# A recommender kernel on one core: VectorE's work on the picked tables and on V cut into pieces

## The chip, the cores and the metric

One Trainium2 chip, one of its cores. The metric is the device time of one execution in microseconds (us). Three timed runs of the kernel before gave 289.67, 287.50 and 286.51 us, a median of 287.5 us. One more execution was profiled. In this text PE is the matrix engine (TensorE), DVE is VectorE, ACT is ScalarE, POOL is GpSimd and SP is SyncE, as the rows name them; ns are nanoseconds.

## The reference, cut to what matters

```python
e = stack([tbl_f[ids[:, f]] for f in range(26)], axis=1)        # (1024, 26, 32)
x1 = einsum('bik,bjk,hij->bhk', e, e, W1) + b1                   # (1024, 128, 32)
x2 = einsum('bik,bjk,hij->bhk', x1, e, W2) + b2                  # (1024, 128, 32)
z = concat([x1, x2], axis=1).sum(-1)                             # (1024, 256)
h = relu(concat([z, dense_ctx], axis=1) @ W_top1 + b_top1)       # (1024, 512)
h = relu(h @ W_top2 + b_top2)                                    # (1024, 256)
y = h @ W_top3                                                   # (1024, 1)
```

Twenty-six embedding tables are read by row numbers, two layers of products of three fields are formed and summed over the 32 places of an embedding, and a small network follows. All inputs are float32.

## The kernel before, in words

**Tiles and fields.** The 1024 rows of the batch are eight tiles of 128. Because the sum over the 32 places is taken at the end, the sum of x2 is a cubic form in the 26 fields. Its coefficients, a matrix V of 128 rows and 30 blocks of 128 columns (16 in chunk 0, 14 in chunk 1), are computed once from W1 and W2. For each tile PE then makes T, the sums of products of three fields (`make_t`, L853), and multiplies it with V (`make_z`, L872), and the small network follows (`mlp`, L892 to L908, and `top3`, L918).

**Where the embeddings come from.** POOL fetches one field of one tile by one indirect DMA: L398 for the first six fields of tile 0, and L383 for all others. Six fields have small tables (1000 rows, laid out as eight slices of 128 with 32 values each). In tile 0 they are fetched like the others; in tiles 1 to 7 they are picked by PE with products of one-hot matrices (`pick`, L832). So POOL issues 6 + 20 indirect DMAs for tile 0 and 20 for each later tile. After the first four of tile 1 stand six more, L414, which fetch the parts of V from a scratch tensor in HBM (udram) into `other`. POOL's program is in this order, with nothing else in it: tile 0, four fields of tile 1, waits for udram's writes (L409) and for two passes of picking (L411), the six of L414, the other 16 fields of tile 1, then tiles 2 to 7 in a loop. Before each tile of that loop it waits for the tile's row numbers and for `emb_ready` of the tile two ahead.

**DVE's order of work.** DVE has one program too. It makes one-hot matrices (`make_hots`, L458, whose second input is in PSUM), then splits the picked tables into three bfloat16 parts (L467 to L473): a cast of `flat` into `parts[:, :, 0, :]`, a subtraction of that part from `flat`, a cast, a subtraction and a cast, each over all 48 x 32 = 1536 values of a partition. Between two of them it waits on the semaphore `table_step`, which the one ahead has raised. `table` is the front of V's memory; ACT later writes V over it. Small preparations follow (L476 to L522), the first third of tile 0 (`first_tile`: `turn`, L535, then `products`, L557 to L587), `split_dense` (L497, L499), `add_parts` (L485), the rest of tile 0, and one more `make_hots`. Then comes V (L621 to L632): for each of the two chunks V += `other[c][0]`, V += `other[c][1]` and V *= `mult`, each over the whole chunk (2048 values of a partition in chunk 0, 1792 in chunk 1), and each waiting on `v_step` for the one ahead. `v_ready` is raised after each chunk; `make_z` waits for it, and SP waits for the second before it loads the row numbers of the later tiles. Tile 1 and the later tiles follow (`tile`).

**Who waits for a tile.** `turn` waits for the fetched rows of a group of fields (in three groups, of 7, 9 and 4 fetched fields), `products` for `turn` and for PE's use of the tile before (`half_used`), ACT's `fill_mov` (L664) for `turn`, and `make_t` for both. PE works through `pick` (three passes for tiles 1 to 4, three for tiles 5 to 7), `make_t`, `make_z` and `mlp` in the order of its program.

Of the kernel before, what the change touches and what calls it, by code (L numbers as in the profile page):

```python
# [12 lines left out]
ALU = mybir.AluOpType  # L13
# [7 lines left out]
H = 128  # L21
# [10 lines left out]
NPICK = len(PICKED)  # L32
SLICES = 8
# [3 lines left out]
PAIR = 2  # L37
# [47 lines left out]
TC1 = T0N  # L85
TCOLS = 32
TONE = (16, TC1 + 10)


ORDER = list(range(3, F)) + list(range(3))  # L90
VN = (16, 14)
V0 = (0, 16)
# [79 lines left out]
def build(nc, io, tables, out):  # L172
    with ExitStack() as ctx:
        def sb(name, shape, dt=F32):
            return ctx.enter_context(nc.sbuf_tensor(name, shape, dt))
# [13 lines left out]
        V = sb("V", [P, VB * H])  # L189
# [7 lines left out]
        parts = sb("parts", [P, NPICK * SLICES, 3, K], BF16)  # L197
# [28 lines left out]
        other = [[x[:, t * n * H:(t + 1) * n * H] for t in range(2)] for x, n in zip((t_flat[1], scratch), VN)]  # L226
# [10 lines left out]
        small = columns(small_all, SMALL) | columns(top_all, TOP) | columns(dense_all, DENSE)  # L237
# [30 lines left out]
        table_step = sem("table_step")  # L268
# [34 lines left out]
        v_step = sem("v_step")  # L303
        v_ready = sem("v_ready")
# [119 lines left out]
        def _(dve):  # L424
# [20 lines left out]
            def make_hots(i):  # L445


                late = i >= PASSES // 2
                n = len(LATER if late else FIRST) * P
                shape = [P, SLICES, n // 2, 2]  # L450
                two = cps[:, 0:SLICES].bitcast(F16).rearrange("p (s t) -> p s t", t=2).unsqueeze(2).to_broadcast(shape)
                for f in range(i % 3 * PAIR, (i % 3 + 1) * PAIR):
                    if late:
                        dve.wait_ge(late_cast, 1)
                    else:
                        dve.wait_ge(spread_free, f + 1)
                    ids = ids16[:, f * n:(f + 1) * n].rearrange("p (m t) -> p m t", t=2).unsqueeze(1).to_broadcast(shape)
                    nc.vector.tensor_tensor(slots[late][f].rearrange("p s (m t) -> p s m t", t=2), ids, two,  # L458
                                            ALU.is_equal).then_inc(hot_ready, 1)
# [4 lines left out]

            dve.wait_ge(table_loaded, 16)
            flat = table.rearrange("p (f k) -> p f k", k=K)
            for k in range(3):  # L467
                last = nc.vector.tensor_copy(parts[:, :, k, :], flat)
                last.then_inc(table_step, 1)
                if k < 2:  # L470
                    dve.wait_ge(table_step, 2 * k + 2)
                    nc.vector.tensor_tensor(flat, flat, parts[:, :, k, :], ALU.subtract).then_inc(table_step, 1)
                    dve.wait_ge(table_step, 2 * k + 3)  # L473

            dve.wait_ge(small_loaded, 16)
            nc.vector.tensor_tensor(small["w1a"], small["w1a"], small["w1b"], ALU.add).then_inc(w1r_ready, 1)  # L476
# [32 lines left out]
            for c in range(3):  # L509
                chunk = small["z1a"][:, c * H:(c + 1) * H]  # L510
                last = nc.vector.tensor_scalar(chunk, chunk, small["zmult"][:, c:c + 1], None, ALU.mult)
# [8 lines left out]
            for n in range(2):  # L520
                nc.vector.memset(prod[n][:, :, PAD0:SINGLE0], 0.0)
                last = nc.vector.memset(prod[n][:, :, NS - 1:NS], 1.0)  # L522
# [95 lines left out]

            dve.wait_ge(pre_free, PRE)
            make_hots(2)  # L620
            for c in range(2):  # L621
                n = VROWS[c]
                v = V[0:n, V0[c] * H:(V0[c] + VN[c]) * H]
                v3 = v.rearrange("r (j h) -> r j h", h=H)
                m = small["mult"][0:n, V0[c]:V0[c] + VN[c]].unsqueeze(2).to_broadcast([n, VN[c], H])
                for t in range(2):
                    for k, (chunk, *_) in enumerate(VPARTS):
                        if chunk == c:
                            dve.wait_ge(v_gathered[2 * k + t], 16)
                    nc.vector.tensor_tensor(v, v, other[c][t][0:n, :], ALU.add).then_inc(v_step, 1)  # L630
                    dve.wait_ge(v_step, 2 * c + t + 1)
                nc.vector.tensor_tensor(v3, v3, m, ALU.mult).then_inc(v_ready, 1)  # L632
            add_parts(2)
            dve.wait_ge(pick_rows, 3)
            picked_rows(1, 1)
# [6 lines left out]
            for i in range(PASSES // 2, PASSES):  # L642
                n = i - PASSES // 2 + 1
# [152 lines left out]
        def _(pe):  # L796
# [11 lines left out]
            n = 0  # L808
# [11 lines left out]
            def pick(i):  # L820


                late = i >= PASSES // 2
                pe.wait_ge(table_step, 6)
                pe.wait_ge(hot_ready, (i + 1) * PAIR)
                if i > 0:
                    pe.wait_ge(pick_rows, i)
                for t in range(len(LATER if late else FIRST)):
                    for f in range(PAIR):
                        field, at = i % 3 * PAIR + f, (t % 2 * PAIR + f) * 3 * K  # L830
                        for s in range(SLICES):
                            last = nc.tensor.matmul(  # L832
                                pick_banks[t // 2][:, at:at + 3 * K], slots[late][field][:, s, t * P:(t + 1) * P],
                                parts[:, field * SLICES + s, :, :], start=(s == 0), stop=(s == SLICES - 1))
                last.then_inc(pick_full, 1)
# [89 lines left out]
            for c, b, nb in VSTEPS:  # L925
                bk = n % 4
                pe.wait_ge(pre_free, n - 3)
                if (c, b) == (1, 11):
# [3 lines left out]
                    last = nc.tensor.matmul(tps[bk][LOW:P, 0:nb * H], lhs, w2[:, 14 * H:17 * H], start=True, stop=True)  # L932
# [27 lines left out]
            with pe.Fori(2, TILES // 2) as it:  # L960
                for par in range(2):
                    n = 2 * it + par
# [73 lines left out]
```

## Time and profile before

| what | value |
|---|---|
| timed runs | 289.67, 287.50, 286.51 us; median 287.5 us |
| the profiled execution's own time | 284.16 us |
| its span in the profile | 282.3 us |
| around the span | 1.9 us |
| mean granted clock of PE | 0.939 of full speed |
| busy: PE, PE weight loads, DVE, ACT, POOL | 247.0, 226.3, 162.7, 185.8, 196.1 us |

The span is the time from the first to the last instruction of the profiled execution; an engine's busy time counts its instructions, not its waits nor the issuing of DMAs. For an indirect DMA of POOL the busy time is the work of writing its descriptors; the transfer follows it.

### The profile page before, as it was taken

To read this page: it belongs to the slowest core of one execution; us is meant where nothing else is said; L and a number is where in the kernel's file an instruction comes from. 1 tells how busy PE (TensorE), PEld (TensorE's weight loads), DVE (VectorE), ACT (ScalarE), POOL (GpSimd) and SP (SyncE) were. 2 spreads that over 40 slices of the span, in tenths; PEclk is the share of its full clock that TensorE was granted. 3 is DMA by queue.
4 is the path that set the end of the run, shared out by engine and by line. 5 is a ranking of instruction groups with operands and counts; after the bars stand their busy time and mean duration, and the time that the engine had idled before them with its cause. 6 is when DMAs were issued, how large, how long until landed. Compare 5 with 4: busy or idle time off the path is not lost.

```text
span 282.3 us, 6318 instructions
## 1 busy us (share of the span) xinstructions
PE 247.0 (87%) x2282; PEld 226.3 (80%) x2282; DVE 162.7 (58%) x530; ACT 185.8 (66%) x562; POOL 196.1 (69%) x176
## 2 busy tenths in 40 slices
PE   3799971999775999899989996999699879999996
PEld 1345651999665999799989996999698879999895
DVE  4997974999758219947584654435443544381000
ACT  4865541993427765789388937992898278949913
POOL 5787877788878778877877777778777777740000
PEclk9999977599986899999999997999999959999999
DMA  5977885860500011000101110010101000100000
GB/s 168 386 200 171 195 180 178 300 267 9 196 16 13 12 22 23 14 16 14 27 14 16 21 19 16 14 26 17 16 12 31 12 12 14 24 15 1 0 17 1
DMA packets 19796, 19.10 MB, mean 68 GB/s; under 512 B 4810, under 2 KB 18134, under 8 KB 19261
## 3 DMA queue, kind: packets, MB, share of 16 engines
q1 hardware_dynamic: 13755, 12.13, 15.4%
q0 software_dynamic: 6016, 6.66, 9.7%
q8 instruction: 14, 0.23, 0.3%
q14 instruction: 9, 0.07, 0.1%
q10 hardware_dynamic: 2, 0.00, 0.0%
HBM read 13.32 MB, written 4.52 MB: 63 GB/s over the span
## 4 chain that ended last, share of the span: by engine, by line
POOL 51%; PE 26%; issue 16%; DMA 3%; ACT 2%; SPq 1%; POOLq 0%; DVE 0%; ACTq 0%
POOL rows L383 49%; PE tps L853 9%; PE tps L816 7%; PE zps L872 5%; DMA weights<-in_w 2%; PE tps L935 1%; POOL scratch L414 1%; PE tps L899 1%; ACT mov L664 1%; DMA rows<-in_tbl,idx 1%; POOL T L414 1%; PE mps L908 1%; PE tps L918 1%; PE wps L832 0%; PE mps L832 0%
## 5 line engine op out<-in xcount | busy, mean ns | idle before, releaser
L383 POOL DMA_INDIRECT rows<-in_tbl,idx x160 | 183.5, 1147 | 48.8 <-issue 48.5
L853 PE MATMUL tps<-mov,prod 128*121 128x108 f32 (+1 forms) x1024 | 104.7, 267 | 21.9 <-ACT mov L664 21.9
L853 PEld LDWEIGHTS tps<-mov,prod 128*121 128x121 f32 (+1 forms) x1024 | 103.4, 182 | 23.4 <-ACT mov L664 14.7
L664 ACT COPY mov<-emb 32x256 f32<-32x256 f32 (+1 forms) x128 | 50.4, 394 | 33.0 <-DVE emb L535 31.6
L872 PE MATMUL zps<-T,V 121*128 121x128 f32 (+1 forms) x480 | 55.6, 277 | 0.8 <-issue 0.8
L872 PEld LDWEIGHTS zps<-T,V 121*128 121x128 f32 (+1 forms) x480 | 54.2, 192 | 2.2 <-issue 2.2
L557 DVE TENSOR_TENSOR prod<-emb 128x480 f32<-128x480 f32 (+2 forms) x80 | 39.0, 520 | 0.0
L535 DVE STREAM_TRANSPOSE emb<-rows 128x416 f32<-128x416 f32 (+2 forms) x24 | 16.1, 672 | 37.2 <-DMA rows<-in_tbl,idx 37.2
L689 ACT COPY T<-tps 121x272 f32<-121x272 f32 x64 | 24.6, 385 | 5.8 <-PE tps L853 4.4
L565 DVE TENSOR_TENSOR prod<-emb 128x32 f32<-128x32 f32 (+3 forms) x192 | 26.6, 195 | 0.0
L693 ACT COPY T<-tps 64x224 f32<-64x224 f32 x64 | 21.6, 337 | 3.7 <-PE tps L853 2.3
L580 DVE TENSOR_TENSOR prod<-emb 128x208 f32<-128x208 f32 (+2 forms) x48 | 14.3, 299 | 11.1 <-PE tps L853 9.8
L686 ACT COPY singles<-tps 13x208 f32<-13x208 f32 x64 | 20.0, 324 | 0.8
L816 PE MATMUL tps<-weights 128*128 128x512 f32 (+3 forms) x48 | 18.5, 548 | 2.2 <-DMA weights<-in_w 2.2
L816 PEld LDWEIGHTS tps<-weights 128*128 128x128 f32 (+1 forms) x48 | 8.4, 192 | 13.0 <-issue 13.0
L690 ACT COPY T<-tps 64x160 f32<-64x160 f32 x64 | 18.3, 286 | 0.0
L899 PE MATMUL tps<-z,top 128*128 128x128 f32 x128 | 17.0, 291 | 0.0
L908 PE MATMUL mps<-h,top 128*128 128x128 f32 x128 | 16.8, 284 | 0.0
L713 ACT ACTIVATE z<-zps,cin_bk 128x128 f32<-128x128 f32 x8 | 2.9, 367 | 21.0 <-PE zps L872 21.0
L899 PEld LDWEIGHTS tps<-z,top 128*128 128x128 f32 x128 | 16.5, 208 | 0.0
L759 ACT COPY scratch<-tps 128x512 f32<-128x512 f32 (+3 forms) x24 | 11.4, 509 | 6.6 <-PE tps L816 4.5
L908 PEld LDWEIGHTS mps<-h,top 128*128 128x128 f32 x128 | 15.7, 190 | 0.0
(81 smaller groups left out, 220.5 us busy)
## 6 DMA issues: line engine op xcount, KB each, us to landing
udram<-scratch SPq DMA_DIRECT2D x22, 169.0 KB
rows<-in_tbl,idx POOLq DMA_INDIRECT x166, 2.4
weights<-in_w SPq DMA_DIRECT2D x2, 832.0 KB, 7.9
scratch<-in_pids SPq DMA_DIRECT2D x1, 1152.0 KB, 6.0
top<-in_top SPq DMA_DIRECT2D x1, 1028.0 KB, 7.7
dense<-in_dense SPq DMA_DIRECT2D x1, 770.0 KB, 10.2
V<-in_picked SPq DMA_DIRECT2D x1, 768.0 KB, 7.7
small<-in_small SPq DMA_DIRECT2D x1, 657.5 KB, 10.2
```

What stands on the lines that cost most here:

```text
L383: nc.gpsimd.indirect_dma_start(out=rows[par][:, f * K:(f + 1) * K], out_offset=None, in_=tables[FIELDS[f]], in_offset=bass.IndirectOffsetO ...
L557: return nc.vector.tensor_tensor(q[:, :, row:row + np_ * width].rearrange("p u (a b) -> p u a b", b=width)[:, :, :, b0:b0 + nq], e[:, :, p ...
L565: nc.vector.tensor_tensor(q[:, :, row:row + w], e[:, :, p0 + p:p0 + p + 1].to_broadcast([P, U_HALF, w]), e[:, :, p0 + p + 1:p0 + np_], ALU ...
L664: last = nc.scalar.copy(mov[h][g * K:(g + 1) * K, :, g, 1 + f0:1 + f1], emb[par][g * K:(g + 1) * K, h * U_HALF:(h + 1) * U_HALF, f0:f1])
L686: nc.scalar.copy(x, full[LOW:LOW + HALF, 1:1 + HALF, :, :]).then_inc(tps_free[bank], 1)
L689: nc.scalar.copy(into(T[par][0:RN[0], 0:T0N, :]), full[0:RN[0], 10:, :, :])
L693: nc.scalar.copy(into(T[par][LOW:P, TC1:TC1 + T1N, :]), full[0:LOW, 4:, :, :])
L816: nc.tensor.matmul(tps[n % 4][0:r1 - r0, 0:nq * H], w1f[:, g * HALF * F + r0:g * HALF * F + r1], w2[:, first:first + nq * H], start=True, ...
L853: last = nc.tensor.matmul(tps[bk][0:RN[c], v * w:(v + 1) * w], prod[h][:, u, R0[c]:R0[c] + RN[c]], mov[h][:, u, :, M0[c]:M0[c] + MN[c]], s ...
L872: last = nc.tensor.matmul(zps[:, 0:P], V[0:rn, v:v + H], T[par][0:rn, c * TC1 + b, :], start=(c == 0 and b == 0), stop=(c == 1 and b == VN ...
L899: last = nc.tensor.matmul(tps[s][:, 0:P], small["top1"][:, k * N1 + s * P:k * N1 + (s + 1) * P], z[:, k, :], start=False, stop=(k == 0))
L908: last = nc.tensor.matmul(mps[:, m * P:(m + 1) * P], small["top2"][:, w:w + P], h1[:, k, :], start=(k == 0), stop=(k == 3))
```

## The change

The three casts and two subtractions of the picked tables are each made in three pieces of 16 x 32 = 512 values of a partition. The pieces of one step are issued one after the other, and each piece waits only for the same piece of the step ahead, three instructions back: 15 instructions instead of 5. V's additions and products are made in pieces of four blocks (512 values): four pieces for a chunk's step, the last one of chunk 1 having two blocks (256 values), each waiting only for the same piece of the step ahead: 24 instructions instead of 6. `v_ready` is raised by the last product of a chunk. PE's wait for the split tables counts 16 steps instead of 6. Nothing else is changed.

```diff
+PIECE = 4
...
             flat = table.rearrange("p (f k) -> p f k", k=K)
+            cuts = [(f * SLICES, (f + PAIR) * SLICES) for f in range(0, NPICK, PAIR)]
             for k in range(3):
-                last = nc.vector.tensor_copy(parts[:, :, k, :], flat)
-                last.then_inc(table_step, 1)
+                for n, (a, b) in enumerate(cuts):
+                    if k > 0:
+                        dve.wait_ge(table_step, 2 * k * len(cuts) - len(cuts) + n + 2)
+                    nc.vector.tensor_copy(parts[:, a:b, k, :], flat[:, a:b, :]).then_inc(table_step, 1)
                 if k < 2:
-                    dve.wait_ge(table_step, 2 * k + 2)
-                    nc.vector.tensor_tensor(flat, flat, parts[:, :, k, :], ALU.subtract).then_inc(table_step, 1)
-                    dve.wait_ge(table_step, 2 * k + 3)
+                    for n, (a, b) in enumerate(cuts):
+                        dve.wait_ge(table_step, 2 * k * len(cuts) + n + 2)
+                        nc.vector.tensor_tensor(flat[:, a:b, :], flat[:, a:b, :], parts[:, a:b, k, :], ALU.subtract
+                                                ).then_inc(table_step, 1)
...
+            step = 0
             for c in range(2):
                 n = VROWS[c]
-                v = V[0:n, V0[c] * H:(V0[c] + VN[c]) * H]
-                v3 = v.rearrange("r (j h) -> r j h", h=H)
-                m = small["mult"][0:n, V0[c]:V0[c] + VN[c]].unsqueeze(2).to_broadcast([n, VN[c], H])
+                pieces = [(b, min(b + PIECE, VN[c])) for b in range(0, VN[c], PIECE)]
                 for t in range(2):
                     for k, (chunk, *_) in enumerate(VPARTS):
                         if chunk == c:
                             dve.wait_ge(v_gathered[2 * k + t], 16)
-                    nc.vector.tensor_tensor(v, v, other[c][t][0:n, :], ALU.add).then_inc(v_step, 1)
-                    dve.wait_ge(v_step, 2 * c + t + 1)
-                nc.vector.tensor_tensor(v3, v3, m, ALU.mult).then_inc(v_ready, 1)
+                    for b0, b1 in pieces:
+                        v = V[0:n, (V0[c] + b0) * H:(V0[c] + b1) * H]
+                        if t > 0:
+                            dve.wait_ge(v_step, step - len(pieces) + 1)
+                        nc.vector.tensor_tensor(v, v, other[c][t][0:n, b0 * H:b1 * H], ALU.add).then_inc(v_step, 1)
+                        step += 1
+                for k, (b0, b1) in enumerate(pieces):
+                    v3 = V[0:n, (V0[c] + b0) * H:(V0[c] + b1) * H].rearrange("r (j h) -> r j h", h=H)
+                    m = small["mult"][0:n, V0[c] + b0:V0[c] + b1].unsqueeze(2).to_broadcast([n, b1 - b0, H])
+                    dve.wait_ge(v_step, step - len(pieces) + k + 1)
+                    last = nc.vector.tensor_tensor(v3, v3, m, ALU.mult)
+                last.then_inc(v_ready, 1)
...
-                pe.wait_ge(table_step, 6)
+                pe.wait_ge(table_step, 1 + 5 * NPICK // PAIR)
```

## Rows read from the trace of the kernel before

**Rows 1.** The page's chain of work that ended last, shares of the span by engine

```profile
POOL 51%; PE 26%; issue 16%; DMA 3%; ACT 2%; SPq 1%; POOLq 0%; DVE 0%; ACTq 0%
```

**Rows 2.** Waits of POOL's L383: total us, times, longest us

```profile
POOL rows L383 <- issue: 48.5, 159, 0.3
```

**Rows 3.** The instructions of line L383: duration ns min/median/max, first and last start

```profile
L383 POOL DMA_INDIRECT rows<-in_tbl,idx x160: 940/944/2897, 11.1 to 249.6; - x160
```

**Rows 4.** The chain, in order of time, from 215 us on: start us, us, what

```profile
222.96 2.68 DMA rows<-in_tbl,idx
...
227.94 14.49 PE tps L853 x128
```

**Rows 5.** Timeline of POOL around the casts: start us, us, line, [idle before]

```profile
14.83 1.52 POOL L383 DMA_INDIRECT rows<-in_tbl,idx  x1 [0.30 <-issue]
16.65 2.48 POOL L383 DMA_INDIRECT rows<-in_tbl,idx  x1 [0.30 <-issue]
...
23.72 0.94 POOL L383 DMA_INDIRECT rows<-in_tbl,idx  x1 [0.30 <-issue]
```

**Rows 6.** Timeline of DVE at the casts and subtractions

```profile
15.27 0.95 DVE L468 CAST parts<-V 128x1536 bf16<-128x1536 f32 x1
16.26 1.76 DVE L472 TENSOR_TENSOR V<-V,parts 128x1536 f32<-128x1536 f32 x1
...
20.84 0.96 DVE L468 CAST parts<-V 128x1536 bf16<-128x1536 f32 x1
21.72 0.42 DVE L476 TENSOR_TENSOR small<-small 128x256 f32<-128x256 f32 x1
```

**Rows 7.** Timeline of POOL around V's additions and products

```profile
57.46 1.91 POOL L383 DMA_INDIRECT rows<-in_tbl,idx  x1 [0.30 <-issue]
...
61.99 2.02 POOL L383 DMA_INDIRECT rows<-in_tbl,idx  x1 [0.30 <-issue]
...
70.37 0.94 POOL L383 DMA_INDIRECT rows<-in_tbl,idx  x1 [0.30 <-issue]
```

**Rows 8.** Timeline of DVE at V's additions and products

```profile
56.27 4.61 DVE L630 TENSOR_TENSOR V<-V,T 128x2048 f32<-128x2048 f32 x2
60.91 2.29 DVE L632 TENSOR_TENSOR V<-V,small 128x2048 f32<-128x2048 f32 x1
63.12 4.08 DVE L630 TENSOR_TENSOR V<-V,scratch 128x1792 f32<-128x1792 f32 x2
...
69.17 0.55 DVE L485 TENSOR_REDUCE prow<-wps 128x128 f32<-128x384 f32 x1
```

**Rows 9.** Timeline of DVE in tile 1's first products

```profile
72.73 1.13 DVE L557 TENSOR_TENSOR prod<-emb 128x480 f32<-128x480 f32 x2
73.78 0.28 DVE L565 TENSOR_TENSOR prod<-emb 128x32 f32<-128x32 f32 x2
...
74.91 1.14 DVE L557 TENSOR_TENSOR prod<-emb 128x480 f32<-128x480 f32 x2
75.96 0.30 DVE L565 TENSOR_TENSOR prod<-emb 128x32 f32<-128x32 f32 x2
80.12 0.70 DVE L535 STREAM_TRANSPOSE emb<-rows 128x288 f32<-128x288 f32 x1 [3.86 <-DMA rows<-in_tbl,idx]
```

**Rows 10.** Timeline of POOL beside those products

```profile
72.86 1.33 POOL L383 DMA_INDIRECT rows<-in_tbl,idx  x1 [0.30 <-issue]
74.50 2.50 POOL L383 DMA_INDIRECT rows<-in_tbl,idx  x1 [0.31 <-issue]
```

**Rows 11.** The chain before 60 us: POOL's sequencer at L411, and the first L414

```profile
43.68 0.04 POOLq L411
...
48.37 0.99 POOL T L414
```

**Rows 12.** Timeline of PE from 48 us on: the pass of L872 for tile 0, and L853 for tile 1

```profile
67.30 6.93 PE L872 MATMUL zps<-T,V 121*128 121x128 f32 x60
...
87.60 14.68 PE L853 MATMUL tps<-mov,prod 128*121 128x108 f32 x128 [4.93 <-ACT mov L664]
```

## The prediction, made before the changed kernel ran

> **What bounds the kernel now.** I read the page's chain first, because it says whose work the end follows from: half of the span lies on POOL, and DVE, the engine that the change edits, has none of it [rows 1]. The reader should ask at once how an edit of DVE can move the end. The waits of POOL come next [rows 2]: in 159 of its 160 DMAs of L383 nothing is waited for but the issue, 0.3 us each. POOL is a stream without a hole. Its grid is 0.94 us for writing one DMA's descriptors and 0.30 us between two, 1.25 us in all. The third view is the spread of one DMA [rows 3]: the median is 0.944 us, the longest 2.897. What exceeds 0.94 is time lost in the stream. Last comes the end of the chain [rows 4]: tile 6's last fetch lands at 225.6, PE starts that tile's products at 227.94, and from there PE's program runs to the end of the span at 282.3 without another fetch in the chain. So whatever POOL loses or wins before 222.96 moves the end by as much, as long as nothing else is late.
>
> Where the stream loses is seen by laying POOL's timeline over DVE's. At the casts and subtractions four DMAs take from 14.83 to 23.72, 8.89 us where four of the grid take 5.00: 3.9 us lost [rows 5, 6]. At V six DMAs take from 57.46 to 70.37, 12.91 us instead of 7.50: 5.4 us lost [rows 7, 8]. These two places, 9.3 us, are all that the change can touch on the chain.
>
> The mechanism can be read from the ends. The DMA that starts at 61.99 ends at 64.01, 0.81 us after the product of V ended (60.91 + 2.29 = 63.20) [rows 7, 8]. The one that starts at 14.83 ends at 16.35, 0.13 after the first cast (15.27 + 0.95 = 16.22); the one at 16.65 ends at 19.13, past the subtraction's end at 18.02 by 1.11, which is one more cast and 0.12 [rows 5, 6]. I take it that the DMA needs something early that DVE holds in an instruction with two SBUF inputs, and something late that a float32 cast holds.
>
> **The change on DVE itself.** An instruction behind a wait on its predecessor costs a fixed part: two additions of 2048 take 4.64 us from 56.27 to 60.91, 2.32 each, and three steps of 1792 from 63.12 to 69.17 take 2.02 each; 0.30 us for 256 values is somewhat over 1.04 ns a value, which leaves some 0.19 of 2.32 [rows 8]. Without a wait, the two rectangles of L557 (3 x 10 x 16 = 480 values, and 5 x 5 x 16 = 400) take 1.05 us from 72.73 to 73.78, so 0.13 for two, 0.07 each [rows 9]. A piece of 512 is thus 0.53 + 0.07 = 0.60 us, one of 256 is 0.34. Its wait is for an instruction three back, raised more than 1 us before (for casts, 0.7 us), so I take it as met. V: chunk 0 has 12 pieces, 7.2 us; chunk 1 has 9 of 512 and 3 of 256, 6.4 us; together 13.6 instead of 12.9 (56.27 to 69.17), so +0.7 us. The last cast went from 20.84 to 21.72 without a wait behind it, 0.88 us for 1536 values; in pieces (0.88 - 0.07)/3 + 0.07 = 0.34 us each, 1.03 for three, and three pieces of subtraction take 1.81. The five steps are 3 x 1.03 + 2 x 1.81 = 6.7 us instead of 6.45 (15.27 to 21.72) [rows 6]: +0.3. If the waits were not met, 28 added instructions at 0.12 more would add 3.4 us in all.
>
> This is not on the chain. DVE waits 3.86 us at 80.12 for tile 1's second group [rows 9]. PE reaches `make_z` at 67.30, when chunk 0 is ready (63.5 instead of 63.2), and gets to chunk 1 after 16 of 30 blocks, at about 71.0, when that is ready too (about 70.0) [rows 8, 12]. SP's load of the late row numbers goes 0.7 us later and is needed only after tile 1's products. Counted: 0. If the cover goes, it is at most these 0.7 us.
>
> **The change on POOL.** This is where the sum is. In the V run a DMA's early need comes about 0.1 us after its start and is met when the piece then running ends; after that it takes 0.82 us, then 0.30 to the next start and 0.1 to the next need: 1.22 us after an end. Pieces end each 0.60 us, so the second end after (1.20) is just missed or just caught, and the wait alternates between nearly 0 and 0.58. I take 0.37 us for each DMA, between these. Over 13.6 us, less the first one's lead, 8 DMAs are made in place of six, with 8 x 0.37 = 3.0 us lost instead of 5.4: -2.4 us. The bounds: every need is met at once (-5.4), or each waits a full 0.58, seven of them, 4.1 lost (-1.3). Beyond that lies the case in which DVE hands over without letting POOL in, the first rival below.
>
> In the cast run a need meets a piece of 0.60 or 0.34 us instead of 1.76 us. The late need may still meet casts in a row, 1.03 us long, as before (0.96). Five DMAs at 0.5 us each lose 2.5 instead of 3.9: -1.4 us. Bounds: 5 x 0.2 (-2.9), or 4 x 1.0 (0).
>
> What is late next? The six DMAs of L414 wait for udram's writes and for picking; POOL's sequencer passes that at 43.68, and the first L414 runs at 48.37 [rows 11]. Up to 4.7 us of earlier arrival is free. Tile 1 has 4.93 us of PE idle ahead of L853 [rows 12] and 3.86 + 0.7 us of room on DVE [rows 9], so a gain at V up to about 4 us goes through; above it DVE's own work binds tile 1. The later tiles take it over unchanged.
>
> Sum: -2.4 - 1.4 + 0 = -3.8 us. The profiled execution would go from 284.16 to 280.4. It was quicker than the median of the timed runs by 3.3 us, so on that median the forecast is 287.5 - 3.8 = 283.7 us.
>
> A page bears on this: by the Trainium skill, "SBUF — State Buffer", section "Who interferes with whom", an instruction of VectorE with two SBUF inputs, or in a 2-port mode, and one of GpSimd share a pair of ports, and the first to start holds it for its whole instruction. The trace agrees for the large ones, with 0.81 us from the end of DVE's instruction to the DMA's [rows 7, 8]. By that rule a wait ends with the instruction that it met, so it is at most 0.6 us here, and the sum lies between the two bounds above. But one row speaks against it: the DMA at 74.50 took 2.50 us, although DVE's instructions there were all under 0.7 us [rows 9, 10].
>
> **The rivals.** *A: POOL isn't let in between pieces.* Today each wait on `v_step` leaves a hole of some 0.03 us between two instructions. The pieces leave none: the next is already begun when one ends. The DMA at 72.86 got through at the end of the first L557 (1.33 us, 0.39 lost). The next, at 74.50, ended at 77.00; less 0.82 that is 76.18, past the ends of both L557 and at the end of the run (75.96 + 0.30) [rows 9, 10]. So in a run without holes one DMA may wait for all that is left of it. For it speaks that row and the 2.897 maximum [rows 3]; against it that the other was let in, and that at 63.12 DVE began before 63.20 and POOL still got in [rows 7, 8]. The price, in V's run of 24 pieces: if the third or fourth DMA is caught, three pass in 3.75 us and 13.6 - 3.75 - 1.0 = 8.9 us are lost instead of 5.4, +3.5. The cast run is 6.7 us long: caught early, it loses 5 us instead of 3.9, +1.1; in half of the cases, +0.5. Time: 287.5 + 4.0 = 291.5 us. It decides once the two places lose more than 9.3 us together.
>
> *B: nothing that can be told.* Some handovers let POOL in and some don't, and the mean loss comes out between 6.5 and 12 us for both places, or the later tiles lose in their own product runs (elsewhere 160 x (1.147 - 0.944) = 32 us are lost in all of L383, by the page's mean) what was won. Time: 287.3 us.
>
> *C: all needs are met at once.* -5.4 - 2.9 = -8.3, cut to about -6.5 where DVE binds tile 1. Time: 281.0 us. The near tie of 1.20 and 1.22 us speaks against it.
>
> **How the numbers follow.** Forecast 283.7 with a chance of 0.39, A 0.27, B 0.25, C 0.09. One per cent is 2.9 us, which is about what a measurement of this kernel can tell from no change. The forecast's own range runs from -1.3 to -6.5 (281.0 to 286.2); about 0.3 of its 0.39 lies below -2.9, and with C and a part of B that makes faster 0.43. B and the rest of the forecast make the same 0.31, A 0.26. The range for 8 in 10 goes from 281.0 (C's value) to 291.5 (A's).
>
> **What would show it.** Right: in the profile after, the DMAs beside the pieces take under 1.6 us each, eight instead of six fall into V's run, POOL still waits for nothing, tile 1 starts on PE about 3.8 us earlier with a shorter idle ahead of it. DVE's V run is 13.6 us long. Wrong: a DMA of 3 us or more beside the pieces (A), V's run over 14.5 us (the waits three back are not met), or an end that doesn't follow POOL's stream.

## The result and the profile after

The changed kernel took 274.68, 277.39, 279.54 and 292.75 us, a median of 278.5 us against 287.0 us for the kernel before in the same comparison; the ratio is 0.968 (95% interval 0.961 to 0.975). By the ratio that is 9.1 us less (by the medians 8.5), where 3.8 us less was forecast, and 278.5 us is below the stated range. All ratios here leave out executions that stand apart from the others, as the 292.75, and so are not the quotients of the medians. That execution was not profiled; two like it were, and come back below.

The profiled execution took 274.68 us, with a span of 272.8 us (before: 282.3). The page of the changed kernel, its chain by engine and its costliest group:

```profile
POOL 50%; PE 18%; issue 16%; DMA 8%; DVE 4%; SPq 1%; ACT 1%; POOLq 1%
...
L385 POOL DMA_INDIRECT rows<-in_tbl,idx x160 | 173.0, 1081 | 48.8 <-issue 48.5
```

The chain is still POOL's [rows 1]. A mean of 1081 ns instead of 1147 over 160 DMAs is 10.6 us less in the stream. DVE is in the chain now, with 4%, through V's run. The path is in the chain, in order of time:

```profile
66.13 0.36 SPq L358
...
67.05 5.51 DMA idx<-in_ids
```

SP waits for the end of V's run (66.10), issues the load of the late row numbers, and behind it the one of tile 2's row numbers, which lands at 72.56. POOL's first fetch of tile 2 starts at 74.05. From the passing of such a wait to the DMA behind it POOL takes 0.76 us elsewhere (44.75 to 45.51), so this path came with some 0.7 us to spare. It matters again in e13 and e15.

POOL's timeline of the changed kernel beside the casts (start us, us, line, [idle before]):

```profile
14.70 0.98 POOL L385 DMA_INDIRECT rows<-in_tbl,idx  x1 [0.30 <-issue]
15.98 1.06 POOL L385 DMA_INDIRECT rows<-in_tbl,idx  x1 [0.30 <-issue]
17.35 0.94 POOL L385 DMA_INDIRECT rows<-in_tbl,idx  x1 [0.30 <-issue]
18.60 1.09 POOL L385 DMA_INDIRECT rows<-in_tbl,idx  x1 [0.30 <-issue]
19.99 1.24 POOL L385 DMA_INDIRECT rows<-in_tbl,idx  x1 [0.30 <-issue]
21.54 1.08 POOL L385 DMA_INDIRECT rows<-in_tbl,idx  x1 [0.30 <-issue]
22.92 0.94 POOL L385 DMA_INDIRECT rows<-in_tbl,idx  x1 [0.30 <-issue]
```

Six DMAs from 14.70 to 22.92 are 8.22 us for six of the 1.25 us grid, 7.5: 0.7 us lost where [rows 5] lost 3.9. The same view beside V, and tile 2's first fetch at its end:

```profile
43.44 0.99 POOL L385 DMA_INDIRECT rows<-in_tbl,idx  x1 [0.30 <-issue]
45.51 0.94 POOL L416 DMA_INDIRECT T<-udram,vidx  x1 [1.08 <-issue]
...
55.49 1.18 POOL L385 DMA_INDIRECT rows<-in_tbl,idx  x1 [0.30 <-issue]
56.98 0.94 POOL L385 DMA_INDIRECT rows<-in_tbl,idx  x1 [0.30 <-issue]
58.22 0.94 POOL L385 DMA_INDIRECT rows<-in_tbl,idx  x1 [0.30 <-issue]
59.47 0.94 POOL L385 DMA_INDIRECT rows<-in_tbl,idx  x1 [0.30 <-issue]
60.72 0.94 POOL L385 DMA_INDIRECT rows<-in_tbl,idx  x1 [0.31 <-issue]
61.96 1.23 POOL L385 DMA_INDIRECT rows<-in_tbl,idx  x1 [0.30 <-issue]
...
64.75 1.22 POOL L385 DMA_INDIRECT rows<-in_tbl,idx  x1 [0.30 <-issue]
...
74.05 0.99 POOL L385 DMA_INDIRECT rows<-in_tbl,idx  x1 [0.30 <-issue]
```

and DVE's part of it:

```profile
51.76 2.56 DVE L640 TENSOR_TENSOR V<-V,T 128x512 f32<-128x512 f32 x4 [1.12 <-DMA T<-udram,vidx]
54.56 2.50 DVE L640 TENSOR_TENSOR V<-V,T 128x512 f32<-128x512 f32 x4 [0.24 <-DMA T<-udram,vidx]
56.98 2.57 DVE L646 TENSOR_TENSOR V<-V,small 128x512 f32<-128x512 f32 x4
59.47 4.49 DVE L640 TENSOR_TENSOR V<-V,scratch 128x512 f32<-128x512 f32 x8
63.88 2.22 DVE L646 TENSOR_TENSOR V<-V,small 128x512 f32<-128x512 f32 x4
```

Of the DMAs that overlap V's run only those at 55.49, 61.96 and 64.75 are longer than the grid's: (1.18 - 0.94) + (1.23 - 0.94) + (1.22 - 0.94) = 0.8 us lost, where [rows 7] lost 5.4. V's run is 51.76 to 66.10, 14.3 us with 0.24 idle. It begins 4.5 us earlier than in [rows 8].

The gain can be laid out along POOL's stream. Two more rows of its timeline of before are a fetch beside tile 1's second group of products and tile 2's first fetch:

```profile
82.30 1.68 POOL L383 DMA_INDIRECT rows<-in_tbl,idx  x1 [0.30 <-issue]
84.28 0.94 POOL L383 DMA_INDIRECT rows<-in_tbl,idx  x1 [0.30 <-issue]
```

Tile 2's first fetch starts at 74.05 instead of 84.28, 10.2 us earlier, and the span is 9.5 us shorter. The shares, by what each DMA takes above 0.944 us: tile 0's fetches lose 3.3 us less (7.5 to 4.2), nearly all beside the casts; the four of tile 1 and V's six 0.6 less; tile 1's other 16 lose 7.0 less (8.1 to 1.1), of which 4.6 beside V, 1.7 beside tile 1's first products [rows 9, 10] and 0.7 beside its second group (82.30 above). Against that stands 0.8 us of new idle time ahead of the first fetch of V's parts (45.51 above). Behind tile 2's first fetch nothing was won: from there to the end of the span it is 198.0 us before and 198.8 us after, and the DMAs of tiles 2 to 7 lose 17.0 and 17.1 us. So the mean granted clock of PE, 0.939 before and 0.975 after, is not where the gain comes from.

### The profile page after: what moved, and what is told of

It is laid out like the page before. It is cut to its first block, busy times and chain, and to the rows that moved or that the text cites. A ratio compares the mean times of both kernels' runs of the same rounds, so it can differ in the third digit from the quotient of the medians.

```text
span 272.8 us, 6346 instructions
## 1 busy us (share of the span) xinstructions
PE 240.7 (88%) x2282; PEld 219.6 (80%) x2282; DVE 164.2 (60%) x558; ACT 185.6 (68%) x562; POOL 185.2 (68%) x176
## 4 chain that ended last, share of the span: by engine, by line
POOL 50%; PE 18%; issue 16%; DMA 8%; DVE 4%; SPq 1%; ACT 1%; POOLq 1%
POOL rows L385 50%; PE tps L831 7%; PE tps L868 5%; DMA T<-udram,vidx 3%; PE zps L887 3%; DMA weights<-in_w 2%; DVE V L640 2%; DMA idx<-in_ids 2%; DVE V L646 2%; DMA rows<-in_tbl,idx 1%; PE tps L950 1%; PE mps L923 1%; PE tps L914 1%; PE mps L847 0%; PE wps L847 0%
## 5 line engine op out<-in xcount | busy, mean ns | idle before, releaser
L385 POOL DMA_INDIRECT rows<-in_tbl,idx x160 | 173.0, 1081 | 48.8 <-issue 48.5
L868 PE MATMUL tps<-mov,prod 128*121 128x108 f32 (+1 forms) x1024 | 100.9, 261 | 16.5 <-ACT mov L679 16.5
L868 PEld LDWEIGHTS tps<-mov,prod 128*121 128x121 f32 (+1 forms) x1024 | 99.5, 176 | 18.0 <-ACT mov L679 10.4
L831 PEld LDWEIGHTS tps<-weights 128*128 128x128 f32 (+1 forms) x48 | 8.5, 195 | 14.3 <-issue 14.0
L914 PE MATMUL tps<-z,top 128*128 128x128 f32 x128 | 15.6, 275 | 0.0
L914 PEld LDWEIGHTS tps<-z,top 128*128 128x128 f32 x128 | 14.9, 192 | 0.0
```

Of the source, the lines that this page charges most:

```text
L385: nc.gpsimd.indirect_dma_start(out=rows[par][:, f * K:(f + 1) * K], out_offset=None, in_=tables[FIELDS[f]], in_offset=bass.IndirectOffsetO ...
L831: nc.tensor.matmul(tps[n % 4][0:r1 - r0, 0:nq * H], w1f[:, g * HALF * F + r0:g * HALF * F + r1], w2[:, first:first + nq * H], start=True, ...
L868: last = nc.tensor.matmul(tps[bk][0:RN[c], v * w:(v + 1) * w], prod[h][:, u, R0[c]:R0[c] + RN[c]], mov[h][:, u, :, M0[c]:M0[c] + MN[c]], s ...
L914: last = nc.tensor.matmul(tps[s][:, 0:P], small["top1"][:, k * N1 + s * P:k * N1 + (s + 1) * P], z[:, k, :], start=False, stop=(k == 0))
```

## The experiments

Four batches, the kernel before run in each. The changed kernel is called "after" here. Medians of the kernel before in the batches were 284.41, 285.19, 286.98 and 286.11 us.

**One part alone.** e1 has the casts in pieces and V as before; e2 the reverse.

```diff
 # e1, against after
-                pieces = [(b, min(b + PIECE, VN[c])) for b in range(0, VN[c], PIECE)]
+                v = V[0:n, V0[c] * H:(V0[c] + VN[c]) * H]
...
 # e2, against after
-                for n, (a, b) in enumerate(cuts):
-                    nc.vector.tensor_copy(parts[:, a:b, k, :], flat[:, a:b, :]).then_inc(table_step, 1)
+                last = nc.vector.tensor_copy(parts[:, :, k, :], flat)
...
```

> Casts and subtractions in pieces, V as before. Theory T1 (GpSimd's DMA waits, at its start, for the end of the VectorE instruction with two SBUF inputs that then runs, and late for a running cast, so that short instructions cost it little): the DMAs beside the casts lose 0.7 us in all instead of 3.9, those beside V 5.4 us as before; the time falls by 3 us, to 0.990 of before. Rival R1 (the gain comes from V's pieces and what they let start earlier; the cast part's gain is taken back by the wait of GpSimd for udram's writes): 1.00. Rival R2 (VectorE's own waits between its steps were the cost): a gain of under 0.5 us.

> V in pieces of four blocks, casts as before. T1: the DMAs beside V lose about 0.8 us instead of 5.4, those beside the casts 3.9 as before; the time falls by 4.6 us to 6 us, to 0.982 of before. R1: nearly all of the change's gain, 0.97. R2: under 1 us, as the V run on VectorE gets longer, not shorter.

e1: 284.65 us, ratio 1.012 (1.000 to 1.024). Its cast run behaves as T1 says, 0.7 us lost. But nothing reaches the end (the profiled execution, 278.85 us, was the quickest of the four). That is R1's number, but not by R1's way: POOL waits for nothing ahead of V's parts here, its idle time there is 0.30 us. The stream lost elsewhere most of what it had won: its DMAs at the start of V's run are these two,

```profile
52.64 2.71 POOL L416 DMA_INDIRECT scratch<-udram,vidx  x1 [0.30 <-issue]
55.66 2.72 POOL L385 DMA_INDIRECT rows<-in_tbl,idx  x1 [0.30 <-issue]
```

V's run cost 6.9 us instead of 5.4, the four fetches of tile 1 ahead of it 1.5 us more than before, and tile 2's first fetch came at 83.00, only 1.3 us earlier. A gain in the stream moves every later DMA against DVE's work, and what they meet there may cost as much. T1's time was a miss, its mechanism was not.

e2: 279.35 us, ratio 0.987 (0.974 to 1.000). The interval holds T1's 0.982 and not R1's 0.97, but it just reaches 1. The five executions have one at 293.18 us. That one was profiled:

```profile
56.29 0.95 POOL L385 DMA_INDIRECT rows<-in_tbl,idx  x1 [0.30 <-issue]
57.54 13.67 POOL L385 DMA_INDIRECT rows<-in_tbl,idx  x1 [0.30 <-issue]
71.52 0.94 POOL L385 DMA_INDIRECT rows<-in_tbl,idx  x1 [0.30 <-issue]
```

```profile
56.67 4.90 DVE L636 TENSOR_TENSOR V<-V,T 128x512 f32<-128x512 f32 x8
61.49 2.49 DVE L642 TENSOR_TENSOR V<-V,small 128x512 f32<-128x512 f32 x4
63.89 4.36 DVE L636 TENSOR_TENSOR V<-V,scratch 128x512 f32<-128x512 f32 x8
68.18 2.22 DVE L642 TENSOR_TENSOR V<-V,small 128x512 f32<-128x512 f32 x4
```

One DMA took 13.67 us. It ended at 71.21, 0.81 us after the last product of V (68.18 + 2.22 = 70.40). It met the run in its first pieces and wasn't let in at any of the ends of 22 pieces. This is rival A, whole: it is real, it costs 12.7 us, and it comes in some executions.

**Holes or length.** A hole is the 0.03 us that stand between two instructions of DVE when the second waits for the first. e3 is after, with each piece behind a wait for the piece just before it (only chunk 1's first addition has no hole ahead of it). e5 is the kernel before with V's additions and products left out, so V is never completed.

```diff
 # e3 (and the same for table_step)
-                        if t > 0:
-                            dve.wait_ge(v_step, step - len(pieces) + 1)
+                        if step > 0:
+                            dve.wait_ge(v_step, step)
 # e5
-                    nc.vector.tensor_tensor(v, v, other[c][t][0:n, :], ALU.add).then_inc(v_step, 1)
-                    dve.wait_ge(v_step, 2 * c + t + 1)
-                nc.vector.tensor_tensor(v3, v3, m, ALU.mult).then_inc(v_ready, 1)
+                dve.sem_inc(v_ready, 1)
```

> The changed kernel, but each piece waits for the piece just before it, so that a hole stands between any two as in the kernel before. T1: the pieces' length is what counts: the DMAs lose as little as in the changed kernel (under 1.2 us at each place), VectorE's V run is some 3 us longer (24 pieces with 0.12 us more each) and its cast run some 1.7 us longer; the time is that of the changed kernel plus at most 2 us, 0.968 to 0.975 of before. R2 (the removed waits are the gain): no faster than before, 1.00 or more.

> The kernel before with V's additions and products left out (V is then not completed); VectorE only waits for the fetched parts. It shows what GpSimd and the rest lose to V's run in all. T1: the DMAs after the six fetches of V's parts lose nothing until tile 1's products, 5.4 us less than before; VectorE is free 13 us earlier, so the end moves by 5.4 us to 7 us, to 0.978 of before, no more than V's pieces bring. R1 (V's run holds back tile 1 by its own length on VectorE): over 8 us, below 0.972.

e3: 277.29 us, ratio 0.982 (0.969 to 0.995), slower than T1's 0.968 to 0.975, which the interval still meets; e9 below repeats it. R2 is out, since all of DVE's waits are back, and more of them. DVE's V run is 16.6 us, its cast run 8.9 us, and POOL loses 1.6 and 0.2 us beside them. What brings the gain is the short instruction. e5: 279.83 us, ratio 0.982 (0.975 to 0.989), T1's 0.978 and not R1's. Even without V's run the end gains no more than V's pieces bring, and in its trace a DMA beside tile 1's products takes 3.51 us. So V held the kernel before up through POOL's stream, and R1, its own length on DVE, is out.

**More executions, and the size of a piece.** e8 is after once more, e9 is e3 once more, e11 is e9 with the casts as before, e4 is after with `PIECE = 8`.

> The changed kernel once more, in more executions. T1 with T3 (T3: in a run of pieces without holes a DMA that isn't let in at the end of the piece it met waits for the rest of the run, 13 us at V; this strikes in some executions and not in others): most executions near 277 us, about one in four near 291 us, none between 282 and 288. R3 (the long executions come from outside, not from handovers): the long ones are as frequent here as in the two kernels with holes of this batch.

> Pieces at both places, each piece behind a wait for the one before it, in more executions. T1 with T3: the holes let every DMA in at the end of the piece that it met; all executions within 274 to 281 us, median about 277, none near 291; 0.975 of before. R3: some near 291, as in the changed kernel.

> V alone in pieces of four blocks with a wait before each, casts as before. T1 with T3: DMAs beside V lose 1.6 us instead of 5.4 and those beside the casts 3.7 us as before; about 279.5 us, 2.5 to 3 us more than with the casts in pieces too, 0.983 of before, and no execution near 291. R1 (the casts' pieces bring nothing to the end): the same time as e9.

> The changed kernel with V in pieces of eight blocks (1024 values, 1.14 us each) instead of four. T1: a DMA waits up to 1.1 us for the end of a piece and 0.45 us in the mean, so 8 to 9 DMAs beside V lose some 3.5 us instead of 0.8: 2 to 3 us more than the changed kernel in its usual executions, 279.5 us. R4 (only the number of holes or the order of the pieces matters, not their length): as the changed kernel.

e8: six executions from 275.36 to 279.59 and one at 294.85, median 276.44, ratio 0.970 (0.964 to 0.975). The long one was profiled, and POOL's timeline has the same row as e2's:

```profile
55.79 13.68 POOL L385 DMA_INDIRECT rows<-in_tbl,idx  x1 [0.30 <-issue]
```

e9: 275.71 to 278.36, median 277.45, ratio 0.973 (0.968 to 0.979), none long. This is as T1 with T3 said, but one long execution in seven against none in six would not by itself put R3 out; the traces and the count below do more. POOL's timeline of e9 shows the rhythm with holes, a wait of 0.2 us for each DMA:

```profile
57.84 1.14 POOL L385 DMA_INDIRECT rows<-in_tbl,idx  x1 [0.30 <-issue]
59.29 1.15 POOL L385 DMA_INDIRECT rows<-in_tbl,idx  x1 [0.30 <-issue]
60.74 1.15 POOL L385 DMA_INDIRECT rows<-in_tbl,idx  x1 [0.31 <-issue]
```

e11: 281.46 us, ratio 0.978 (0.969 to 0.987), with one execution of 392.13 us that nothing here explains. Beside e9 it has the casts whole, 4.0 us more in the median and tile 2's first fetch at 83.64 instead of 78.31; but that profile is of the second longest of its seven executions, the two ratios are only 0.004 apart (1.3 us), and their intervals overlap. The casts' pieces bring nothing alone (e1); whether they bring something once V's run is cured these runs don't show.

e4: 277.43 us, ratio 0.969 (0.962 to 0.977), as after, with one execution at 286.23. Its DMAs beside V lose even more than T1's 3.5 us, 4.8 us with waits of up to 1.05 us, and tile 2's first fetch is at 78.79, 4.7 us later than in after. The end doesn't show it. So the stream up to tile 2 is worth less to the end than I held. From tile 2's first fetch to the end of the span the profiles so far take 194.0 (e1) to 202.1 us (e11), as the handovers in the later tiles fall (the DMAs of tiles 2 to 7 lose 13.4 us in e1 and 21.2 in e11), and this spread swallows 2 to 3 us.

**How long a run without holes may be.** e12 has in V a hole only ahead of a step (and none between chunk 0's products and chunk 1's first additions, so that eight pieces follow each other there), e6 is after with `PIECE = 2`.

```diff
 # e12
-                        if t > 0:
-                            dve.wait_ge(v_step, step - len(pieces) + 1)
+                        if b0 == 0 and step > 0:
+                            dve.wait_ge(v_step, step)
...
-                    dve.wait_ge(v_step, step - len(pieces) + k + 1)
+                    if k == 0:
+                        dve.wait_ge(v_step, step)
```

> The changed kernel, but in V only the first piece of a step waits for the last addition before it: a hole after four pieces, not after each and not none (between chunk 0's products and chunk 1's first additions there is none, so eight pieces there). T3 (a DMA not let in waits for the next hole): the longest DMA beside V is 2.4 to 5.5 us, never 13; no execution near 292; the usual ones as the changed kernel, 276 to 279 us, 0.972 of before. R5 (one long wait needs a run that begins at a certain time against the DMA, holes don't bound it): a DMA of over 10 us in some execution.

> The changed kernel with V in pieces of two blocks (256 values, 0.34 us each, 45 pieces). T1: as little lost as with four blocks in usual executions, VectorE's V run some 1.2 us longer, and the end the same, 277 us. T3: as the run has no holes, some executions near 292 us still. R4 (the shorter the piece the better, without a floor): under 275.5 us.

e12: 275.69 to 280.13, median 278.45, ratio 0.969 (0.962 to 0.975), none long; the longest DMA beside V took 1.45 us, less than T3's 2.4. This fits T3. It doesn't prove it, since only about one execution in six is long without holes. e6: median 280.40, ratio 0.965 (0.959 to 0.971), with one execution at 295.88. V's run was 15.5 us long and cost 1.3 us, 0.1 for each DMA, which followed each other each 1.34 us, four pieces of 0.34. R4 has nothing for it: none of the seven executions is under 275.5 us.

Taken together, the four kernels whose V run has pieces of two or four blocks and no holes (after, e8, e2, e6) had 4 of 23 executions between 292 and 296 us. The kernels with holes in V's run (e3, e9, e11, e12 and e10, e13 to e16 below) had none above 287.6 us in 53, e11's 392 left out. e4, with pieces of eight blocks and no holes, had none over 286.3 us in six. Two of the four long executions were profiled, and both show the one DMA of 13.7 us; that the other two are the same is taken from their times. The kernel before spreads from 279.48 to 291.06 us in its 48 executions of the four batches, and nothing here explains its long ones.

**What is next in the stream.** e10 is e9 with `split_dense`'s steps of 1024 values in two pieces with holes, e13 also fetches six fields of tile 1 ahead of V's parts (`FIRST_V = NPICK + 6`), e14 also puts SP's load of tile 2's row numbers ahead of the 1152 KB of late row numbers.

```diff
 # e10
-                        nc.vector.tensor_copy(hi, x).then_inc(split_step, 1)
+                        for j in range(0, (B, N1)[n], 512):
+                            if step > 0:
+                                dve.wait_ge(split_step, step)
+                            nc.vector.tensor_copy(hi[:, j:j + 512], x[:, j:j + 512]).then_inc(split_step, 1)
 # e14
+            for g, (f0, f1) in enumerate(GROUPS):
+                sp.wait_ge(gathered[0][g], 16 * (f1 - f0))
+            sp.dma_start(idx[0][:], io["ids"][2 * P:3 * P, :]).then_inc(idx_loaded[0], 16)
             sp.wait_ge(v_ready, 2)
             sp.dma_start(ids_late, ...
```

> e9 (pieces with a wait before each) with split_dense's steps of 1024 values also in pieces of 512, each behind a wait. T1: the three DMAs beside split_dense lose under 1.2 us instead of 2.6. T4 (GpSimd's stream then runs into its wait for udram's writes, which ends near 44.7 us): the idle time ahead of the first fetch of V's parts grows from 0.4 to 0.6 us to about 2 us, and the end stays at 277.4 us, 0.973 of before. R6 (whatever the stream wins, the end wins): 1.4 us less than e9.

> e10 with six instead of four fields of tile 1 fetched ahead of V's parts, so that the time up to 44.7 us is filled. T4: the idle time is gone, tile 2's first fetch comes 1.5 to 2 us earlier than in e9, near 76 us, and the end falls to 275.5 us, 0.967 of before. Rival: V's parts come later, V's run and tile 1 with it, and nothing is won: 277.4 us or more.

e10: 278.88 us, ratio 0.974 (0.970 to 0.979). Tile 0's 20 fetches of L385 lose 1.5 us instead of e9's 3.0, and the stream stands still for it, more than T4 said:

```profile
46.37 1.74 POOL L416 DMA_INDIRECT T<-udram,vidx  x1 [3.94 <-PE mps L855]
```

In e10 it is the wait for the second pass of picking (`pick_full`), not the one for udram's writes, that ends last. So T4 holds but for the name of its gate, and R6 is out.

e13: 278.69 us, ratio 0.971 (0.965 to 0.976). One of its two idle times had only moved; POOL's timeline ahead of tile 2:

```profile
73.14 0.95 POOL L385 DMA_INDIRECT rows<-in_tbl,idx  x1 [0.30 <-issue]
77.03 0.94 POOL L385 DMA_INDIRECT rows<-in_tbl,idx  x1 [2.94 <-DMA idx<-in_ids]
```

Tile 2's first fetch came at 77.03, 1.3 us before e9's 78.31, and the median shows nothing of it: T4's 275.5 us was a miss, though its 0.967 lies in the interval. The wait is the path over SP: V's run, 2.3 us longer with its holes than after's, ends at 69.99, and the load issued at 70.93 lands at 76.21. e14 takes that wait away.

> e13 with SP's load of tile 2's row numbers put ahead of its load of the late tables' row numbers (1152 KB), so that GpSimd needn't wait for them. T4 (the end follows the last fetch, and the stream the waits in it): e13's idle of 2.6 us ahead of tile 2 is gone, tile 2's first fetch comes near 74.5 us, the end 2 to 2.5 us earlier than e13's, 276.0 us, 0.963 of before. Rival (another engine sets the pace of tile 2 already): as e13.

e14: 276.15 us, ratio 0.972 (0.966 to 0.979), tile 2's first fetch at 73.68. The place came as T4 said, the end did not: the median is 2.5 us below e13's, but against the kernel before in its own batch the ratio is as e13's, and T4's 0.963 lies outside the interval.

**Holes where nobody had put any.** e15 is e9 with holes in `products`: after the group of short products and after each rectangle the next instruction waits for it. e16 is e14 and e15 together.

```diff
 # e15
+                def hole(last):
+                    made[0] += 1
+                    last.then_inc(hole_step, 1)
+                    dve.wait_ge(hole_step, (2 * it + par) * (2 * sum(per_half)) + (base + made[0]))
...
-                    triangles(F, 3, 5)
-                    rectangle(A0, 10, 0, 3, 3, 10)
-                    rectangle(A0 + 30, 5, 3, 5, 8, 5)
+                    hole(triangles(F, 3, 5))
+                    hole(rectangle(A0, 10, 0, 3, 3, 10))
+                    hole(rectangle(A0 + 30, 5, 3, 5, 8, 5))
```

> e9 with seven holes for each half of a tile's products: after the group of short products, and after each rectangle, the next instruction waits for the one before. T3 (a hole lets GpSimd in): no DMA over 2.0 us beside products any more, the loss for a tile's 20 DMAs 1.2 us instead of 2.8, in all some 9 us less lost in GpSimd's stream; as TensorE has 1 to 3 us of idle ahead of each tile, at least half of it comes through: 271 to 273 us, 0.953 of before. R7 (the length of VectorE's instructions decides, not holes): unchanged, 277.5 us or, with 84 waits more a pair of tiles on VectorE, slower.

> e14 and e15 together. T3 and T4: both gains add up as far as TensorE's own work allows (24.5 us for a tile against GpSimd's 25 us and its losses): 269 to 271 us, 0.946 of before. Rival (TensorE or VectorE binds the tiles as soon as GpSimd is quicker): as e15.

e15: six executions from 270.57 to 272.22, median 272.19, ratio 0.954 (0.949 to 0.959), as T3 said. No instruction of DVE is shorter or fewer than in e9. (Fourteen holes a tile are 28 waits a pair of tiles, not 84.) The line of POOL's fetches in e9, and in e15 (duration ns min/median/max):

```profile
L385 POOL DMA_INDIRECT rows<-in_tbl,idx x160: 940/945/4051, 11.1 to 244.1; - x160
```

```profile
L386 POOL DMA_INDIRECT rows<-in_tbl,idx x160: 940/945/1744, 11.1 to 231.9; - x160
```

The longest DMA falls from 4.05 to 1.74 us, and tiles 2 to 7 lose 5.8 us in all instead of 17.2. PE's timeline in e15 says why the end doesn't follow with all of it:

```profile
193.35 11.96 PE L882 MATMUL tps<-mov,prod 128*121 128x108 f32 x128 [0.25 <-ACT mov L693]
218.09 11.95 PE L882 MATMUL tps<-mov,prod 128*121 128x108 f32 x128 [0.25 <-ACT mov L693]
242.83 11.96 PE L882 MATMUL tps<-mov,prod 128*121 128x108 f32 x128 [0.25 <-ACT mov L693]
```

These passes begin 24.74 us apart, each with 0.25 us of idle time ahead of it: PE is the bound from tile 4 on. Its granted clock is 1.00 in them, 2.4 GHz. In e9 two such passes, behind idle times of 4.19 and 2.32 us, took 13.23 and 13.24 us at a granted clock of 0.87, as part of each ran at the lower level, 1.2 GHz. Ahead of tile 2 POOL of e15 still stands 2.2 us for its row numbers. e16, with POOL's last fetch 4.2 us earlier still (229.06 against 233.22), took 271.96 us, ratio 0.956 (0.951 to 0.961): its rival came true, and POOL's stream no longer sets the end. e15 beats both kernels of this case: 0.954 of before, and the changed kernel's ratios are 0.968 and 0.970.

## Why the prediction was wrong

The sign, the engine and the place were right; the size was not, 9.1 us for 3.8.

- *POOL's stream bounds the kernel, and DVE's steps reach the end only through it.* Right for this change. In all profiles but e15's and e16's, the end of the span lies 31.1 to 33.5 us behind the end of the last fetch, whether that is at 240.7 (after) or at 260.9 (e8). But the loads behind V's run were put down as needed only after tile 1's products; POOL needs one of them for tile 2, with some 0.7 us to spare in after and none in e13 and e15.
- *DVE's runs get longer, V's to 13.6 us and the casts' to 6.7, at no cost.* Right: 13.7 us in e2 (56.67 to 70.40), 14.3 with the longer pieces of after, and 6.9 from 15.14 to 22.07. Waits three back are met. (The 0.30 us for 256 values are 1.17 ns a value, not somewhat over 1.04; the piece came out at the 0.60 us of the sum all the same.)
- *The loss of a DMA beside the pieces: 0.37 us at V, 0.5 at the casts.* This step failed. Measured are 0.8 us for 11 DMAs and 0.7 us for six, 0.07 and 0.12 each, near the bound of no wait at all. I had weighed 1.22 us from one handover to the next need against 1.20 us for two pieces, and took a miss every second time. But the two runs lock: from 56.98 to 60.72 the DMAs follow each other each 1.25 us, and chunk 0's four products beside them take 2.57 us, where those of e2, with POOL shut out, take 2.49. DVE's piece is some 0.04 us longer when POOL gets in, so two pieces take 1.25 us, just the grid. In e9, with holes, two pieces take 1.45 us and the DMAs follow at 1.45 us too. Term by term: casts -3.2 for -1.4, V -4.6 for -2.4, together -7.8 for -3.8, and each inside the term's own bounds but for the casts', whose lower end was -2.9. Of the prediction's cases, C (all needs met at once, -8.3 before it was cut to -6.5, chance 0.09) lies nearest to this.
- *Nothing else changes in the stream.* This was missing from the sum: 1.7 us more came beside tile 1's first products [rows 9, 10], where four DMAs now lose 0.3 us and 1.95 us were lost, 0.7 us beside its second group, which DVE now reaches when tile 1's fetches are over, and 0.6 us in the first fetches of tile 1 and V's. A DMA's loss there depends on what it meets, so it is no lasting gain: e1, e5 and e6 lost 1.6, 2.6 and 3.2 us at one such DMA.
- *4.7 us of room ahead of V's parts.* It was 2.9 us: the stream came 3.6 us earlier and already waited 0.8 us. Udram's writes ended later too (the sequencer passed L411's counterpart at 44.75 instead of 43.68), and from there to the first fetch of V's parts it is 0.76 us, which the sum left out.
- *Tile 1 caps the gain at V at about 4 us.* Wrong: V's run itself began 4.5 us earlier, because tile 0's last fetch landed at 42.2 instead of 47.9, ahead of most of SP's load of `top`. PE began tile 1's products at 79.08 instead of 87.60. The link to `top` was argued from the two timelines and not tested.
- *Rival A.* Given 0.27; it came in 4 of 23 executions of kernels of this kind (two by their traces, two by their times), and costs 12.7 us, not 4. It was priced as the third or fourth DMA of the run; in both profiles that caught it, it was the first DMA to start within V's run that was shut out, and in no profile a later one of that run. The page of the Trainium skill that was weighed, "SBUF — State Buffer", section "Who interferes with whom", would let the loser in when the instruction ends. The traces agree beside V wherever a hole follows, and differ in e2 and e8, where 22 ends went by.

What stays open is what decides, in a run without holes, whether the first DMA is let in. In e2 and e8 it began 0.27 and 0.26 us after a piece began, and in after's profile two DMAs that began at nearly the same point of a piece (61.96 and 64.75) were let in. They weren't the first of their run, but the one at 55.49 was the first to start within the 20 pieces that follow each other from 54.56 on. It began 0.32 us after a piece did, and was let in at that piece's end. After's profile also has a hole of 0.24 us behind V's fourth piece, from a wait for V's parts (54.56 above), which e2's and e8's don't have.

## What to carry to other kernels

When GpSimd issues a long stream of indirect DMAs, lay its timeline over VectorE's and look for DMAs that are longer than the grid: they name the VectorE instructions to be cut or kept apart. Cut long instructions that read two SBUF inputs into pieces of about half the stream's period (beside V, pieces of 1.14 us lost 4.8 us, of 0.60 us 0.8 and of 0.34 us 1.3, though the ends don't tell the three apart), and keep a wait between pieces. It costs 0.12 us each (V's 24 pieces took 16.6 us in e3 and 13.7 in e2), and no execution with it had the rare wait of 13 us; in the tiles' products it also removed the common ones of 2 to 4 us (e15). Look first whether something waits for the end of the longer run, as POOL did in e13. The gain of one part alone may be lost again at the next place (e1), and it ends where the next engine binds (e16).

## What the runs showed of the hardware that I had not expected

- An indirect DMA of GpSimd that takes 0.94 us took 13.67 and 13.68 us beside 24 VectorE instructions of at most 0.68 us without holes, and ended 0.81 us after the last (e2, e8). With a hole of 0.03 us after each of the same instructions no DMA beside them took over 1.35 us (e3, e9).
- GpSimd and VectorE fell into step: two pieces of 0.60 us were drawn out to 1.25 us, and four DMAs in a row lost nothing (after); with four pieces of 0.34 us the DMAs came each 1.34 us (e6), with two of 0.72 us each 1.45 us (e9).
- Seven holes a half in the tiles' products made VectorE's program longer and the kernel 5 us shorter (277.45 to 272.19 us).
